# Routing each batch inside its own first MLP turn, and ranking the chosen rows one turn later

### What does this kernel compute?

```
logits = h @ gate_W;  probs = softmax(logits)
rw, sel = top_k(probs, 2);  rw = rw / rw.sum(-1)
w_full = sum(one_hot(sel, 8) * rw)
mlp_out = gelu(h @ W1[e] + b1[e]) @ W2[e] + b2[e]      # e = 0..3
kan_out = two layers of (layernorm, rswaf basis, @ W)  # e = 4..7
x = x + sum_e w_full[:, e] * expert_out[e]
```

### What was edited?

Batch b's logits, exponentials, chances, places, shares, second normalization and biases move into turn b, and only batch 0's normalization, transposes and copies stay ahead of turn 0. Turn b also normalizes, transposes and copies batch b + 1, now after chunks 5 and 6 (before: after chunks 2 and 3). VectorE's share finding is split into three pieces with chunks between them. The ranking of the rows that chose KAN experts, and what follows from it, moves from turn 3 to turn 4.

```diff
-    TENSOR_AT, SCALAR_AT, VECTOR_AT = (3, 5, 7), (3, 5, 7), (1, 2, 4, 5, 7)
+    TENSOR_AT, SCALAR_AT = ("logits", "", "", "", "biases", "", "transposes", ""), ("exp", "", "", "", "shares", "", "copy", "")
+    VECTOR_AT = ("top", "chances", "places", "shares", "h0", "biases norm", "", "")
...
-                def chunks(turn, route=None):
-                    e, batch = (0, turn) if isinstance(turn, int) else (turn // B, turn % B)
-                    if route is not None:
-                        stages = router.tensor(pe, route)
-                    if isinstance(turn, int) and turn < B or route is not None:
+                def chunks(turn, route=False, last=False):
+                    e, batch = (0, turn) if route else (turn // B, turn % B)
+                    if route:
+                        stages = router.tensor(pe, turn)
+                        stages["transposes"] = None if last else router.tensor(pe, turn + 1)["transposes"]
                         pe.wait_ge(router.split_ready, turn + 1)
...
-                        if route is not None and f in TENSOR_AT:
-                            stages[TENSOR_AT.index(f)]()
-                        if isinstance(turn, int) and turn == B - 1 and f == 2:
+                        if route and TENSOR_AT[f] and stages[TENSOR_AT[f]]:
+                            stages[TENSOR_AT[f]]()
+                        if isinstance(turn, int) and turn == B and f == 1:
                             dispatch.rank(pe)
...
-                for stage in router.tensor(pe, 0):
-                    stage()
-                chunks(0, 1)
+                router.tensor(pe, 0)["transposes"]()
+                chunks(0, True)
                 with pe.Fori(1, B - 1) as turn:
-                    chunks(turn, turn + 1)
-                chunks(B - 1)
-                with pe.Fori(B, TURNS) as turn:
+                    chunks(turn, True)
+                chunks(B - 1, True, True)
+                chunks(B)
+                with pe.Fori(B + 1, TURNS) as turn:
                     chunks(turn)
...
-                        if isinstance(turn, int) and turn == B - 1:
+                        for name in VECTOR_AT[f].split() if route else ():
+                            if stages[name]:
+                                stages[name]()
+                        if isinstance(turn, int) and turn == B:
                             if f == 0:
                                 dispatch.choose(dve)
-                            elif f == 4:
+                            elif f == 2:
                                 dispatch.find_places(dve)
-                            elif f == 6:
+                            elif f == 5:
                                 dispatch.name_groups(dve)
```

More of the change, by code:

```diff
@@ L999, in biases @@
             ins.then_inc(bias_psum, 1)
-        return h_transposes, logits, biases
+        return {"transposes": h_transposes, "logits": logits, "biases": biases}
     def scalar(act, b):
@@ L1020, in copy_shares @@
             act.copy(sharesT[:].rearrange("e t p -> e (t p)"), pair[0:N8, 1, :]).then_inc(sharesT_ready, 1)
-        return copy_h, exponentials, copy_shares
+        return {"copy": copy_h, "exp": exponentials, "shares": copy_shares}
     def low_part(pool, b):
@@ L1037, in statistics_of_x, with vector @@
         inverse_deviation(settled, x_moments[:, :, 1], x_work[:, 0, :], x_inverse[:], x_work[:, 1, :], x_work[:, 2, :])
-    def vector(dve, b):
-        settled = Count(dve, step, b * STEPS)
+    def vector(dve, b, settled=None):
+        settled = settled or Count(dve, step, b * STEPS + TT - 1)
         tiles = bass.ds(b * TT, TT)
@@ L1075, in norm_h0 @@
                     settled.link(ins)
+            assert settled.n == STEPS - (TT - 1), (settled.n, STEPS)
         def top_logit():
@@ L1080, in top_logit, with find_chances @@
                               negate=True).then_inc(top_ready, 1)
-        def find_shares():
+        def find_chances():
             dve.wait_ge(exp_ready, b + 1)
@@ L1091, in find_shares, with find_places @@
             settled.settle()
+        def find_places():
             dve.sem_inc(const["vector_waited"], 1)
@@ L1100, in find_shares @@
                                       pair_inv[:].unsqueeze(2).to_broadcast([P, TT, 2]), ALU.mult))
+        def find_shares():
             wide = [P, TT, 2, N8]
@@ L1109, in find_shares @@
                                       const["signs"].unsqueeze(1).to_broadcast([P, TT, N8]), ALU.mult))
-            assert settled.n == STEPS, (settled.n, STEPS)
         def add_biases():
@@ L1115, in add_biases @@
             dve.tensor_tensor(Xb, Xb, pair.rearrange("p k (t d) -> p (k t) d", d=D), ALU.add).then_inc(x_done, 1)
-        return norm_h, norm_h0, top_logit, find_shares, add_biases
+        return {"steps": settled, "norm": norm_h, "h0": norm_h0, "top": top_logit, "chances": find_chances, "places": find_places,
+                "shares": find_shares, "biases": add_biases}
     made = Router()
@@ L1458, in chunks @@
                             pass
[L1459 to L1462, removed]
-                        if route is not None and f in TENSOR_AT:
-                            stages[TENSOR_AT.index(f)]()
-                        if isinstance(turn, int) and turn == B - 1 and f == 2:
+                        elif not (isinstance(turn, int) and turn == 0):
+                            down(turn - 1, 0 if route else (turn - 1) // B, FC + f - LAG)
+                        if route and TENSOR_AT[f] and stages[TENSOR_AT[f]]:
+                            stages[TENSOR_AT[f]]()
+                        if isinstance(turn, int) and turn == B and f == 1:
                             dispatch.rank(pe)
                 pe.wait_ge(router.weights_in, 16 * 3)
-                for stage in router.tensor(pe, 0):
-                    stage()
-                chunks(0, 1)
+                router.tensor(pe, 0)["transposes"]()
+                chunks(0, True)
                 with pe.Fori(1, B - 1) as turn:
-                    chunks(turn, turn + 1)
-                chunks(B - 1)
-                with pe.Fori(B, TURNS) as turn:
+                    chunks(turn, True)
+                chunks(B - 1, True, True)
+                chunks(B)
+                with pe.Fori(B + 1, TURNS) as turn:
                     chunks(turn)
@@ L1488, in gelu, with chunks @@
                                    bias=b1[:, bass.ds(e, 1), f]).then_inc(gelu_ready, 1)
-                def chunks(turn, route=None):
-                    if route is not None:
-                        stages = router.scalar(act, route)
+                def chunks(turn, route=False, last=False):
+                    if route:
+                        stages = router.scalar(act, turn)
+                        stages["copy"] = None if last else router.scalar(act, turn + 1)["copy"]
                     for f in range(FC):
[L1494 to L1499, removed]
+                        gelu(turn, 0 if route else turn // B, f)
+                        if route and SCALAR_AT[f] and stages[SCALAR_AT[f]]:
+                            stages[SCALAR_AT[f]]()
+                router.scalar(act, 0)["copy"]()
                 act.wait_ge(b1_in, 16)
-                chunks(0, 1)
+                chunks(0, True)
                 with act.Fori(1, B - 1) as turn:
-                    chunks(turn, turn + 1)
-                chunks(B - 1)
-                with act.Fori(B, TURNS) as turn:
+                    chunks(turn, True)
+                chunks(B - 1, True, True)
+                chunks(B)
+                with act.Fori(B + 1, TURNS) as turn:
                     chunks(turn)
@@ L1529, in _, with chunks @@
                 share_flat = share[:].rearrange("p t e -> p (t e)")
-                def chunks(turn, route=None):
-                    if route is not None:
-                        stages = router.vector(dve, route)
+                def chunks(turn, route=False, last=False):
+                    if route:
+                        stages = router.vector(dve, turn)
+                        stages["norm"] = None if last else router.vector(dve, turn + 1, stages["steps"])["norm"]
                     for f in range(FC):
@@ L1537, in chunks @@
                             before = turn - 1
-                            if isinstance(turn, int):
+                            if route:
                                 add_output(before, 0, before)
@@ L1541, in chunks @@
                                 add_output(before, before // B, before % B)
-                        if route is not None and f in VECTOR_AT:
-                            stages[VECTOR_AT.index(f)]()
-                        if isinstance(turn, int) and turn == B - 1:
+                        for name in VECTOR_AT[f].split() if route else ():
+                            if stages[name]:
+                                stages[name]()
+                        if isinstance(turn, int) and turn == B:
```

(16 more changed lines are left out.)

### What does the profiler show before the change?

The page is one execution under the profiler, slowest core; times in us unless marked ns, Lnnn a source line. Parts: engine busy times, 40 slices in busy tenths (PEclk is TensorE's granted clock), DMA queues, the critical chain, the costliest instruction groups (busy, mean ns, idle before and its releaser), DMA issues. The chain is left out here.

```text
span 2426.7 us, 37922 instructions
## 1 busy us (share of the span) xinstructions
PE 2083.2 (86%) x12304; PEld 1633.5 (67%) x12304; DVE 1525.4 (63%) x2948; ACT 1123.2 (46%) x1606; POOL 652.1 (27%) x532
## 2 busy tenths in 40 slices
PE   2898899499999995976878784989999999999994
PEld 1565555355555545866767673878888988988984
DVE  8666665465565546685737572657766776776763
ACT  2666676246565551321212112546645554664652
POOL 3222121514133113068787861000010000000001
PEclk9999999789999996888989896999999999999997
DMA  2000000100000008075848689989998998999962
GB/s 73 1 1 0 0 0 1 56 19 27 10 17 1 0 1 240 18 264 176 284 160 298 205 303 365 418 346 383 381 371 357 381 375 354 385 384 344 385 258 67
DMA packets 142087, 467.79 MB, mean 193 GB/s; under 512 B 20819, under 2 KB 92754, under 8 KB 112672
## 3 DMA queue, kind: packets, MB, share of 16 engines
q1 hardware_dynamic: 135008, 459.78, 49.7%
q0 software_dynamic: 7008, 7.18, 1.6%
HBM read 381.49 MB, written 89.66 MB: 194 GB/s over the span
## 5 line engine op out<-in xcount | busy, mean ns | idle before, releaser
L1779 PE MATMUL psum<-k_w,k_basis_h 128*128 128x256 f32 (+1 forms) x3648 | 817.0, 321 | 34.9 <-DVE k_basis_l L1853 34.9
L1779 PEld LDWEIGHTS psum<-k_w,k_basis_h 128*128 128x128 f32 x3648 | 600.1, 190 | 96.5 <-DVE k_basis_l L1853 20.2
L1779 PE MATMUL psum<-k_w,k_basis_l 128*128 128x256 f32 (+1 forms) x1824 | 582.0, 319 | 0.0
L1779 PEld LDWEIGHTS psum<-k_w,k_basis_l 128*128 128x128 f32 x1824 | 346.5, 190 | 27.8
L1748 ACT ACTIVATE k_square<-k_a,marks 128x1024 f32<-128x1024 f32 x152 | 173.8, 1143 | 389.1 <-DVE k_a L1872 305.6
L1726 POOL DMA_INDIRECT summed<-k_Y,k_token x38 | 66.8, 1757 | 883.4 <-DVE k_Y L1920 791.2
L1853 DVE SCALAR_TENSOR_TENSOR k_basis_l<-k_square,k_basis_h 128x1024 fp32r<-128x1024 f32 x228 | 279.4, 1226 | 7.8
L819 DVE CUSTOM_DVE_ANT_0 psum<-psum,x_mask_bias 128x512 f32<-128x512 f32 x256 | 176.3, 703 | 142.9 <-PE psum L596 111.4
L1487 ACT ACTIVATE m_hidden<-psum,m_b 128x512 f32<-128x512 f32 x128 | 88.0, 688 | 359.7 <-PE psum L1427 322.7
L1751 ACT ACTIVATE k_square<-k_square 128x1024 f32<-128x1024 f32 x228 | 242.1, 1062 | 7.2
L822 DVE TENSOR_REDUCE s_neg_max<-psum 128x1 f32<-128x512 f32 x256 | 168.1, 687 | 98.0 <-PE psum L596 97.9
(11 more groups left out here) (319 smaller groups left out, 3685.3 us busy)
## 6 DMA issues: line engine op xcount, KB each, us to landing
k_w<-w_split SPq DMA_DIRECT2D x76, 2048.0 KB, 9.9
k_w<-w_split SPq DMA_DIRECT2D x152, 1024.0 KB, 8.5
c_raw<-in_kan_sl_W SPq DMA_DIRECT2D x64, 512.0 KB, 5.7
w_split<-c_high SPq DMA_DIRECT2D x64, 512.0 KB, 2.9
w_split<-c_low SPq DMA_DIRECT2D x64, 512.0 KB, 4.1
listed<-d_blank SPq DMA_DIRECT2D x1, 8712.0 KB, 28.6
k_taken<-listed SPq DMA_DIRECT2D x20, 264.0 KB, 2.7
x_mask<-in_mask SPq DMA_DIRECT2D x4, 1024.0 KB, 5.2
```

Source lines behind the costliest of these rows:

```text
L1779: ins = pe.matmul(o, x[:, r, q, at], w[:, part, q, :], start=(first and q == 0 and i == 0 and opens), stop=(last and q == 3 and i == 2), s ...
```

### What were the times without the change?

| What | Value |
|---|---|
| median of 3 runs | 2426.58 us (2424.68 to 2428.83) |
| profiled execution, its time / its span | 2428.55 us / 2426.7 us |
| busy: PE, DVE, ACT, POOL | 86%, 63%, 46%, 27% |
| granted TensorE clock, mean | 0.935 |
| pieces of a turn at full clock: 6 up products / 12 down products of a chunk | about 1.41 us / 1.43 us |
| logits / transposes of shares / bias products / transposes of rows (PE) | 2.09 / 0.60 / 2.05 / 1.04 us |
| GELU of a chunk / a table load / four exponentials (ACT) | 0.69 / 1.28 / about 1.1 us |
| the two copies of transposed rows (ACT), first start to last end | about 1.9 us |
| two parts of a chunk's hidden values (DVE) | 0.43 + 0.69 us |
| add of the output / normalization / add of the biases (DVE) | 1.65 / 1.37 / 1.22 us |
| chances to shares, undisturbed (971.79 to 975.29, DVE) | 3.5 us |
| second normalization, with 2.2 us of one stretched step (955.43 to 963.84, DVE) | 8.4 us |
| find the places in turn 3 (1085.34 to 1091.50, DVE) | 6.2 us |

### Did it help?

Change in run time: +0.25%.

The changed kernel took 2433.57 us (median of 20 runs), the kernel before 2426.35 us (20 runs beside them); the ratio is 1.0025, 95% interval 1.0016 to 1.0034, so it is slower by about 6.1 us (3.9 to 8.2). The profiled executions are single ones: a span of 2429.4 us after, 2426.7 before.

The account below looks back on a forecast made before the run. GpSimd's cutting of KAN weights after batch 3's low part was taken to set the end; that start summed to 934.1 + 35 + 34 + 31.5 = 1034.6 against 1033.57, so 2428 us was predicted, range 2421 to 2434.

Parts of the forecast that it names:

- within: Whole kernel: the predicted outcome that its time stays within 0.2% of the kernel before; chance 0.53.
- GpSimd's chain from batch 3's low part on sets the end, not TensorE: KAN weight stage: GpSimd's cutting, from batch 3's low part at 1033.57 to the last cut at 1463.08, sets the end.
- The early start is eaten: Turns 0 to 2: turn 0 starts 11.9 us earlier, but copies moved from after chunk 3 to after chunk 6 cancel it.
- Batch 3's low part at 1034.6 us: End of the routing turns: 934.1 + 35 + 34 + 31.5 = 1034.6, against 1033.57 before.
- The change is worth that moment "and little else": Whole kernel: the change counts only through when batch 3's transposed rows are copied; no other cost was given a size.
- Ranking in turn 4 falls into slack: Turn 4: TensorE has slack there; places ready near 1131, just ahead of the sends at about 1134.
- The strongest way to the other side, turns of 29 us: Routing turns: without further waits they stay near TensorE's 29 us of work; copy 9 us earlier, kernel 2418 us.

### Why the prediction missed the loss

I had forecast 2428 us and no measurable change; the kernel became 6.1 us slower (3.9 to 8.2), inside the range of times (2421 to 2434), but by only 0.4 us, and with 0.25% most likely beyond the 0.2% that "within" allows (the interval begins at 0.16%). That the range held is partly luck: a cost for which the sum had no term used it up.

The main cause of the measured loss is not the routing but what came along with it: turn 4 written out of TensorE's loop (its instructions stand in the program by themselves, and are no longer a pass of the loop), so that the ranking could stand in it. With the routing moved alone the kernel took 1.0004 (0.9995 to 1.0014) of the kernel before; with TensorE's turn 4 written out as well 1.0036 (1.0022 to 1.0049); with ScalarE's and VectorE's turn written out instead 1.0004 again. That is shown, as a cost of roughly 8 us on that routing; in the changed kernel, with the ranking moved too, it is about 5 (1.0025 against 1.0004). Its size elsewhere is less sure: in the kernel before, one turn written out measured 1.0009 (0.9996 to 1.0022) and eight turns 1.0018 (1.0008 to 1.0029). The traces do not settle where it arises. In the stage in which GpSimd cuts the KAN weights, it waited 89.8 us for their transfers with TensorE's turn out and 82.0 with the other engines' turn out, but 87.6 in the kernel before and in the changed kernel alike. By what way the written-out turn costs time stays open.

The steps of the prediction, one by one. A batch's low part is GpSimd's last piece of preparing its rows; the next turn waits for it, and behind that of batch 3 GpSimd cuts the KAN weights chunk by chunk.

- *GpSimd's chain from batch 3's low part on sets the end, not TensorE.* Right. With the copies one chunk later the low part came 10.7 us later and the kernel took 13.8 us longer; with five of the chunks cut ahead of that low part it was 15.3 us faster than the changed kernel. What TensorE won went into a longer wait for expert 1's weights, 41.63 us against 17.57 in the two profiles.
- *The early start is eaten.* Right. Turn 0 started 12.1 us earlier (forecast 11.9), and the copies, now behind chunk 6 and a whole route, gave it back: the profile has batch 3's low part at 1036.06 us, against 1033.57 before.
- *Batch 3's low part at 1034.6 us.* The term was mis-sized, slightly: it came at 1036.06. I had taken 35 and 34 us for turns 0 and 1; from low part to low part they took 34.5 and 35.8, and the third low part started 31.9 us into turn 2 (forecast 31.5). That turn 1 was the long one goes with a fall of TensorE's clock at its start (granted 0.50 between 969 and 972 us): in the four profiles with the same slots of the routing in which it did not fall there, turn 1 took 34.2 us. Against batch 0's low part, batch 3's stands 2.75 us later than before in this pair of profiles, 1.2 to 2.0 in those four; by the measured times the routing alone costs 1.0 us (-1.2 to 3.4).
- *The change is worth that moment "and little else".* The step that failed. The diff also took a turn out of TensorE's loop, and no term of my sum held that: 1.0036 with TensorE's turn written out, 1.0004 without. I had read it as a way of writing, because TensorE waits for weights at that very place.
- *Ranking in turn 4 falls into slack.* Right: places ready at 1132.4 (forecast 1131), GpSimd's sends at 1136.5 (forecast about 1134). With the ranking put back into turn 3 nothing was won: 1.0036 (1.0023 to 1.0050) against the 1.0025 of the changed kernel.
- *The strongest way to the other side, turns of 29 us.* It did not come: between batch 0's and batch 3's low parts the turns took 34 to 36 us. Giving the next batch's pieces slots one chunk earlier left batch 3's low part at 103.9 us after batch 0's, against 104.6, which speaks for work that binds there, not slots.

### What carries over to other kernels?

Ask first which engine's chain ends the stage, and then trace your change to the one event that starts that chain; 12 us won on TensorE were worth nothing here, because the chain starts at a copy that came no earlier. Where the chain's own engine idles ahead of that event, give it some of the chain's later work to do there: cutting five of the first 15 KAN chunks ahead of the awaited low part took 15.3 us off the changed kernel. And a turn taken out of a loop is part of a change, to be timed by itself, even if its engine waits for others there. For a cost of 0.3% compare the times of several kernels with and without it; the one pair of profiles, before and after, did not show it.

### What did the runs show of the hardware that I had not expected?

Writing one turn of TensorE's loop out cost about 0.3% on top of the moved routing (1.0036 against 1.0004), while the same on ScalarE and VectorE cost nothing that can be measured (1.0004), and eight turns on three engines in the kernel before cost 0.18%. The Trainium skill, page "Runtime: NRT & Kernel Launch", section "Instruction fetch mechanics", says that a taken branch whose target lies outside the two pages of instructions at hand forces a fetch of that page, and that this is one reason why "kernels prefer full unrolling where possible". Here taking turns out of the loop made no kernel faster, and on TensorE, with the routing moved, it made one slower; full unrolling was not tried, since a loop of 11 turns, or of 4, stays in each of them. No view of the profile shows a wait for instructions.

The clock fell behind a short wait in two profiles, and behind the same wait in four others it did not. TensorE's timeline of the changed kernel at the start of turn 1, and the granted clock (PEclk) of its first 3 us and of two stretches of 35 us that hold about turn 1 and turn 2 (busy time and count for each engine, then clock, DMA share and GB/s):

```profile
968.60 0.54 PE L1432 MATMUL psum<-hT_h,m_w_h 128*128 x1 [1.91 <-POOL hT_l L1029]
968.93 0.63 PE L1432 MATMUL psum<-hT_l,m_w_h 128*128 x1
...
975.07 0.40 PE L1432 MATMUL psum<-hT_l,m_w_h 128*128 x1
```
```profile
969.00:1004.00 35.00, 31.28 (x180) 27.01 (x178) 21.71 (x75) 11.68 (x21) 2.23 (x1) 0.90 0.12 46
1004.00:1039.00 35.00, 30.66 (x182) 26.49 (x183) 23.00 (x77) 11.69 (x21) 3.08 (x3) 0.95 0.00 0
969.00:972.00 3.00, 3.00 (x11) 2.52 (x10) 0.37 (x1) 0.61 (x1) 0.00 (x0) 0.50 1.04 378
```

The same place with the routing moved alone:

```profile
970.53 0.49 PE L1432 MATMUL psum<-hT_h,m_w_h 128*128 x1 [1.91 <-POOL hT_l L1029]
970.86 0.40 PE L1432 MATMUL psum<-hT_l,m_w_h 128*128 x1
```
```profile
970.00:972.00 2.00, 1.47 (x6) 1.24 (x7) 1.26 (x2) 0.00 (x0) 0.28 (x1) 1.00 1.08 387
```

In the changed kernel the same product took 0.63 us behind the wait and 0.40 six microseconds later; the granted clock of 0.50 is the lower of its two levels, 1.2 and not 2.4 GHz. In both kernels TensorE was busy at a granted clock of 1.00 for the 2 us up to the wait, and the wait was 1.91 us. Besides the changed kernel, the clock fell there in the kernel with five chunks cut ahead; in the other four with these slots it stayed at 1.00. Turn 1 took 35.8 us, from low part to low part, in the two and 34.2 in the four. So the wait alone does not decide it, and what does is not shown.
